# Attention and quantized feed-forward block: query and key parts and gelu values put on the partitions by transposing DMAs

**Profile.** How to read it: one execution, slowest core, us unless ns; L and a number is a source line. 1 busy time by engine, 2 the same in 40 slices (tenths; PEclk the granted TensorE clock), 3 DMA queues, 4 the chain that set the end, 5 groups by cost and what they waited for, 6 DMA issues and landing times.

```text
span 426.8 us, 7722 instructions
## 1 busy us (share of the span) xinstructions
PE 322.3 (76%) x2268; PEld 184.7 (43%) x2282; DVE 308.3 (72%) x713; ACT 250.6 (59%) x369; POOL 220.1 (52%) x395
## 2 busy tenths in 40 slices
PE   0235676679979798589878799679987997797776
PEld 0222344336634465245643465345633563354333
DVE  3998878977699668767689658976797477535442
ACT  2728457586547664567537564575647764865570
POOL 5300132544854575535754475655764576567561
PEclk9999999698999899989999699999999999999899
DMA  5999952520044202620045201530053101000001
GB/s 189 329 238 327 270 158 69 156 62 14 2 142 150 56 2 92 181 61 13 0 126 161 59 0 72 174 99 3 2 167 102 28 2 49 2 0 27 25 2 49
DMA packets 41808, 39.04 MB, mean 91 GB/s; under 512 B 4191, under 2 KB 32863, under 8 KB 41189
## 3 DMA queue, kind: packets, MB, share of 16 engines
q1 hardware_dynamic: 39086, 30.26, 24.8%
q10 hardware_dynamic: 2688, 8.39, 5.4%
HBM read 21.31 MB, written 4.19 MB: 60 GB/s over the span
## 4 chain that ended last, share of the span: by engine, by line
PE 24%; DVE 22%; POOL 19%; issue 15%; ACT 9%; SPq 4%; DMA 2%; POOLq 1%; ACTq 1%; DVEq 0%
PE ps_q L891 6%; POOL h_int L524 4%; POOL pT L571 4%; PE ps_f L975 4%; DVE neg_max L1190 4%; SPq L364 4%; ACT junk L700 3%; PE ps_f L937 3%; PE ps_s L872 2%; PE ps_f L966 2%; POOL lim_h L505 2%; PE ps_q L817 2%; DVE xn L1120 2%; POOL gain_h L499 2%; POOL inv_h L510 2%
## 5 line engine op out<-in xcount | busy, mean ns | idle before, releaser
L710 ACT ACTIVATE pT<-ps_s,exp_scale 128x768 f32<-128x768 f32 x64 | 57.6, 900 | 61.4 <-PE ps_s L873 61.3
L571 POOL TENSOR_SCALAR_AFFINE_SELECT pT<-pT 128x256 f32<-128x256 f32 x128 | 51.8, 428 | 64.2 <-ACT pT L710 61.6
L1190 DVE TENSOR_REDUCE neg_max<-ps_s 128x3 f32<-128x384 f32 x128 | 65.1, 551 | 16.7 <-PE ps_s L851 16.5
L937 PE MATMUL ps_f<-w_sign,yT 128*128 128x512 f16 x256 | 70.0, 398 | 6.2 <-ACT h L694 4.5
L975 PE MATMUL ps_f<-w_sign,hT 128*128 128x512 f16 x256 | 59.3, 379 | 5.8 <-ACT hT L726 4.7
L891 PE MATMUL ps_q<-pT,v_aug 128*64 128x256 f32 (+1 forms) x512 | 59.3, 355 | 3.9 <-POOL pT L571 3.7
L694 ACT ACTIVATE h<-ps_f,dq_y 128x512 f32<-128x512 f32 x64 | 42.4, 682 | 18.2 <-PE ps_f L941 17.9
L891 PEld LDWEIGHTS ps_q<-pT,v_aug 128*64 128x64 f32 x512 | 32.8, 143 | 27.6 <-issue 11.9
L1291 DVE TENSOR_REDUCE amax_h<-h 128x1 f32<-128x1024 f32 x32 | 38.2, 1211 | 8.4 <-ACT h L694 8.4
L846 PE MATMUL ps_s<-k_stack,q_stack 96*128 96x128 f16 x128 | 30.1, 235 | 14.4 <-DMA q_stack<-ql 7.8
L937 PEld LDWEIGHTS ps_f<-w_sign,yT 128*128 128x128 f16 x256 | 24.2, 102 | 35.9 <-ACT h L694 10.9
(11 more groups left out here) (131 smaller groups left out, 661.3 us busy)
## 6 DMA issues: line engine op xcount, KB each, us to landing
x_in<-in_x SPq DMA_DIRECT2D x8, 512.0 KB, 3.5
kT<-in_ctxT SPq DMA_DIRECT2D x8, 512.0 KB, 4.5
v_in<-in_ctx SPq DMA_DIRECT2D x8, 512.0 KB, 3.6
h<-in_w1T ACTq DMA_DIRECT2D x4, 1024.0 KB, 8.1
k_stack<-kh SPq DMA_DIRECT2D x64, 64.0 KB, 2.4
q_stack<-qh SPq DMA_DIRECT2D x64, 64.0 KB, 2.1
h<-in_w2T ACTq DMA_DIRECT2D x4, 1024.0 KB, 5.7
out_y<-y_out SPq DMA_DIRECT2D x16, 256.0 KB, 2.1
```

Source lines behind the costliest of these rows:

```text
L571: last = pool.affine_select(out=diag, in_=diag, pattern=[[0, 2], [1, P]], compare_op=ALU.is_ge, fill=0.0, base=0, channel_multiplier=-1)
L710: act.activation(pT[p % 4][:], ps_s[0][:, :, 0:CAUSAL], ACT.Exp, scale=exp_scale[b.par][:]).then_inc(exp_done, 1)
L937: pe.matmul(ps_f[k % 2][:, :], yT[:, c, t, :], w1_sign[:, c, cols], start=c == 0, stop=False)
L1190: dve.tensor_reduce(neg_max[:, :, ORDER[i]], score_bank(i)[:, 0:CAUSAL].rearrange("p (s k) -> p s k", k=P), AX.X, ALU.max, negate=True).th ...
```

**Timings so far.**

| | before |
|---|---|
| time, median of 3 runs | 431.06 us (427.05 to 439.77) |
| time of the profiled execution | 428.56 us |
| its span | 426.8 us |
| busy in the span: TensorE, weight load | 322.3 us (76%), 184.7 us (43%) |
| VectorE, ScalarE, GpSimd | 308.3 us (72%), 250.6 us (59%), 220.1 us (52%) |
| one batch in the repeating part, 234 to 281 us: TensorE, VectorE, ScalarE, GpSimd busy | 39.40, 36.49, 27.85, 27.38 us of 47 |
| DMA share in it, and from 0 to 20, 20 to 40 and 40 to 60 us | 0.26, and 0.79, 1.05, 0.77 |
| mean of one: copy of gelu values on ScalarE, on VectorE; high key part; copy of queries | 1.02, 0.69; 0.77; 0.59 us |
| first gelu transposes of that batch, its first down matmuls | start at 239.78, 246.16 us |

**Computes.**

```python
def reference(x, ctx_2048, g_xattn, g_ffn, L0_ffn_w1, L0_ffn_b1, L0_ffn_w2, L0_ffn_b2):
    x = x + jnp.tanh(g_xattn[0]) * _L0_xattn_ref(_layernorm(x, axis=-1), ctx_2048, ctx_2048)  # causal softmax, 16 heads
    x = x + jnp.tanh(g_ffn[0]) * _L0_ffn_ref(_layernorm(x, axis=-1), L0_ffn_w1, L0_ffn_b1, L0_ffn_w2, L0_ffn_b2)
    return x

def bit_linear(x, w, b, dim_in):          # used twice, 512 -> 2048, gelu, 2048 -> 512
    x_norm = simple_rms_norm(x, dim_in)
    x_q = activation_quant(x_norm)        # round to -128..127 with one scale per token
    w_q = weight_quant(w)                 # sign(w) * mean(|w|)
    return jnp.einsum('bsd,od->bso', x_q, w_q) + b
```

**Modification.** The query and key parts are now written in token order, side by side for each head, `[token, tile, head, part * 32 + channel]`, and a transposing DMA for each tile and each half of the heads (128 x 1024 float16, 256 KB) puts them on the partitions of `q_stack` and `k_stack`: 4 for the queries and 4 for the keys of a batch. TensorE's transposes of the queries, the second copy of the context (`kT`) and the 64 KB DMAs are gone; the high parts are ScalarE's, two of the three blocks in one instruction. The gelu values go by 4 more transposing DMAs a batch; since nothing takes the 1536 off now, a matmul of a constant -1536 against the column sums of the weight signs opens each down projection. The weights are loaded through four staging buffers in place of two, and the first step's order is shifted accordingly.

```diff
+            def turn(stacked, src, t, half, done):
+                heads = slice(HALF * half, HALF * half + HALF)
+                sp.dma_start_transpose(stacked[:, heads, t * P:(t + 1) * P],
+                                       src[:, t, heads, :].rearrange("p h e -> p (h e)")
+                                       ).then_inc(done[half], 16)
...
+            def move_h(f, t, half, last_step=False):
...
+                cols = slice(half * INNER // 2, (half + 1) * INNER // 2)
+                sp.dma_start_transpose(hT[t][:, 8 * half:8 * half + 8, :],
+                                       h_int[t][:, cols]).then_inc(h_moved[t][half], 16)
...
+                if attn and not (isinstance(n, int) and n == 1):
+                    turn_q(b, 0)
+                    turn_q(b, 1)
+                if not isinstance(n, int) or n >= 2:
+                    for t in range(NT):
+                        for half in range(2):
+                            move_h(n - 2, t, half)
                 if prep:
-                    load_k(sp, later, n + 1)
-                if attn:
-                    stack_q(b, 0)
-                    stack_q(b, 1)
+                    turn_k(nxt, 0)
+                    turn_k(nxt, 1)
...
             def q_high(b):
-                for half in range(2):
-                    act.wait_ge(q_turned, 2 * b.n + half + 1)
...
-                    act.activation(qh[:, 2 * half:2 * half + 2, :],
-                                   ps_q[half][:],
-                                   ACT.Copy).then_inc(qh_ready, 1)
+                act.wait_ge(xn_ready, b.n + 1)
...
+                for t in range(NT):
+                    act.activation(blocks(q_src, t, slice(0, 2)),
+                                   xn[:, t].rearrange("p (h e) -> p h e", e=HD)[:, :, None, :]
+                                   .to_broadcast((P, H, 2, HD)), ACT.Copy).then_inc(qh_ready, 1)
+
+            def k_high(b):
...
+                for t in range(NT):
+                    act.activation(blocks(k_src, t, slice(0, 3, 2)),
+                                   v_in[b.par][:, t][:, :, None, :].to_broadcast((P, H, 2, HD)),
+                                   ACT.Copy, scale=k_scale[:]).then_inc(kh_ready, 1)
...
-            def turn_h(f, t, half, last_step=False):
...
+            def down(f, t, half, k_needed=0, last_step=False):
...
+                    pe.matmul(bank, offset[:], w2_part[:], start=True, stop=False)
+                pe.wait_ge(h_moved[t][half], 16 * (f + 1))
+                for i in range(8 * half, 8 * half + 8):
+                    last = pe.matmul(bank, hT[t][:, i, :], w2_sign[:, i, :],
+                                     start=False, stop=i == NI - 1)
...
             def q_low(b):
...
+                for t in range(NT):
+                    dve.wait_ge(qh_ready, NT * b.n + t + 1)
+                    dve.tensor_tensor(q_src[:, t, :, 2 * HD:3 * HD],
+                                      xn[:, t].rearrange("p (h e) -> p h e", e=HD),
+                                      q_src[:, t, :, 0:HD], ALU.subtract).then_inc(ql_ready, 1)
```

More of the change, by code:

```diff
@@ L55 @@
 LONE = EARLY - 2
-ORDER = [4 * c + j for j in range(4) for c in range(NC)]
+ORDER = list(range(H))
+WB = 4
 K_TOP = 16.0
@@ L229, in build @@
         dq_h = sb("dq_h", [P, NT])
-        h_int = [sb(f"h_int{t}", [P, INNER], F16) for t in range(NT)]
-        hT = [sb(f"hT{t}", [P, NI, P], F16) for t in range(NT)]
+        h_int_all = sb("h_int", [P, NT, INNER], F16)
+        hT_all = sb("hT", [P, NT, NI, P], F16)
+        h_int = [h_int_all[:, t, :] for t in range(NT)]
+        hT = [hT_all[:, t] for t in range(NT)]
+        stage = [h[0][:, :], h[1][:, :], h_int_all[:].rearrange("p t n -> p (t n)").bitcast(F32),
+                 hT_all[:].rearrange("p t i q -> p (t i q)").bitcast(F32)]
+        w2_part = sb("w2_part", [P, D], F16)
+        offset = sb("offset", [P, P], F16)
         y_out = [sb(f"y_out{t}", [P, D]) for t in range(NT)]
@@ L242, in build, with block, blocks @@
         maxT_ps = ps_s[1][0:2 * H, 0, CAUSAL:512].bitcast(F16)
-        mag_ps = ps_f[0][:, 0:2]
+        mag_ps = ps_q[1][:, 1, 0:2]
         def k_all_ps(n):
-            return ps_f[0][:, 0:P] if isinstance(n, int) and n <= 2 else ps_s[1][:, 1, CAUSAL:512]
-        b1_part = [h_int[i][0:BIAS].bitcast(BF16) for i in range(2)]
+            if isinstance(n, int) and n < 3:
+                return ps_f[1][:, 0:P] if n < 2 else ps_s[1][:, 1, CAUSAL:512]
+            return ps_f[0][:, 0:P]
+        def block(src, b):
+            return src[:, :, :, b * HD:(b + 1) * HD]
+        def blocks(src, t, which):
+            return src[:, t].rearrange("p h (c e) -> p h c e", e=HD)[:, :, which, :]
         ps_o = ps_f[1][:, :].rearrange("p (t e) -> p t e", t=NT)
@@ L323, in build @@
         h_int_ready = sem("h_int_ready")
-        h_turned = sem("h_turned")
-        hT_ready = sem("hT_ready")
+        w2_summed = sem("w2_summed")
+        w2_part_ready = sem("w2_part_ready")
+        h_moved = [[sem(f"h_moved{t}{half}") for half in range(2)] for t in range(NT)]
         down_ready = sem("down_ready")
@@ L345, in load_x @@
             eng.dma_start(x_in[b.par][:], x_d[b.n]).then_inc(x_loaded[b.par], 16)
[L347 to L353, removed]
-        def _(sp):
[L355 to L381, removed]
@@ new lines, in _, with load_v, turn_q, turn_k @@
+        @engines.sync
+        def _(sp):
+            def load_v(b):
+                if not isinstance(b.n, int) or b.n >= 2:
+                    hold(sp, passed['sp'], v_ready, b.n - 1)
+                    hold(sp, passed['sp'], kl_ready, NT * (b.n - 1))
+                sp.dma_start(v_in[b.par][:], v_d[b.n]).then_inc(v_loaded[b.par], 16)
+            def turn(stacked, src, t, half, done):
[3 more added lines that the diff above has]
+                                       ).then_inc(done[half], 16)
+            def turn_q(b, half):
+                for t in range(NT):
+                    if half == 0:
+                        if t == 0 and (not isinstance(b.n, int) or b.n >= 2):
+                            hold(sp, passed['sp'], shifted_ready, PAIRS * (b.n - 1))
+                        hold(sp, passed['sp'], ql_ready, NT * b.n + t + 1)
+                        hold(sp, passed['sp'], qh_ready, NT * b.n + t + 1)
+                    turn(q_stack[b.par], q_src, t, half, q_stacked[b.par])
+            def turn_k(b, half):
+                for t in range(NT):
+                    if half == 0:
+                        if t == 0 and (not isinstance(b.n, int) or b.n >= 2):
+                            hold(sp, passed['sp'], shifted_ready, PAIRS * (b.n - 1))
+                        hold(sp, passed['sp'], kl_ready, NT * b.n + t + 1)
+                        hold(sp, passed['sp'], kh_ready, NT * b.n + t + 1)
+                    turn(k_stack[b.par], k_src, t, half, k_stacked[b.par])
@@ L402, in _ @@
-            load_v(1)
+            load_x(sp, sp.wait_ge, second)
+            load_v(second)
+            sp.wait_ge(src_made, 2)
+            for half in range(2):
+                turn_q(first, half)
+                turn_k(first, half)
             def place_b1():
+                sp.wait_ge(bias_cleared, 2)
                 sp.wait_ge(b1_split, 1)
-                for part in range(1, 3):
-                    rows = slice(3 * part, 3 * part + 3)
-                    sp.dma_start(b1_parts[rows], b1_part[part - 1][rows]).then_inc(b1_placed, 16)
+                for row in range(BIAS):
+                    sp.dma_start(b1_parts[row:row + 1, :], b1_cut[:, row // 3, :]).then_inc(b1_placed, 16)
@@ L411, in later @@
             def later(semaphore, value):
                 hold(sp, passed['sp'], semaphore, value)
+            def move_h(f, t, half, last_step=False):
+                if half == 0 and (t == 0 or last_step):
+                    later(h_first_ready, f + t + 1)
+                elif last_step:
+                    later(h_int_ready, 3 * f + t + 1)
+                else:
+                    later(h_int_ready, 3 * f + 2 * t + half)
+                cols = slice(half * INNER // 2, (half + 1) * INNER // 2)
+                sp.dma_start_transpose(hT[t][:, 8 * half:8 * half + 8, :],
+                                       h_int[t][:, cols]).then_inc(h_moved[t][half], 16)
@@ L421, in step @@
                 if not ffn:
[L422 to L431 removed]
+                    load_v(Batch(2, 1, 0))
+                    for half in range(2):
+                        turn_q(nxt, half)
+                    for half in range(2):
+                        turn_k(nxt, half)
+                    place_b1()
+                    return
+                if attn and not (isinstance(n, int) and n == 1):
[3 more added lines that the diff above has]
+                    for t in range(NT):
+                        for half in range(2):
+                            move_h(n - 2, t, half)
+                if prep:
+                    turn_k(nxt, 0)
+                    turn_k(nxt, 1)
```

(116 more changed lines are left out.)

334 lines of the change are left out of this document (126 added, 208 removed).

**Forecast.** No engine was taken as full; the order of short steps handing over to one another sets the time. 431 - 18 (repeating part) - 5 (start) + 4 (last batch) = 412 us, range 386 to 456 us.

**Outcome.** Run time went up by 3.5%.

The changed kernel takes 449.23 us (median of 5 runs, 442.35 to 452.09) against 431.06 us. Executions at a lower granted clock take some per cent longer, and ratios are formed of the fast ones alone, so that this one is 1.035, with a 95% interval of 1.028 to 1.043, and not the 1.042 of the two medians. Timed again on another chip, in the same rounds as two of the experiments, it took 450.74 us against 431.82 us, ratio 1.042 (1.036 to 1.049). The profiled execution is the fastest of the five, 442.35 us with a span of 440.2 us; it ran at a mean granted clock of 0.934, the four others at 0.888 to 0.919.

The account below looks back on a forecast made before the run.

Parts of the forecast that it names:

- 5.0 us a batch off TensorE: TensorE's in-order queue, repeating part: 2.5 + 1.1 + 0.85 + 0.55 us leave; 35 us in seven batches, about half counted, 18 us.
- The part for the queries: TensorE, each batch: the wait for normalized queries, 2.5 us, and their transposes, 1.1 us, leave its queue.
- The part for the gelu values: TensorE, each batch: two stretches on the chain for rounded gelu values, 0.85 and 0.55 us, leave its queue.
- The start, forecast 5 us shorter: Start of the kernel: loses the second copy of the context and runs four weight buffers deep, 5 us saved.
- The end, forecast 4 us longer: Last batch: nothing hides the gelu values' way; four 256 KB DMAs in two pairs, 2.1 us to land, add about 4 us.
- The way to the other side: DMA queue: twelve transposes at 4 us or more need 48 us a batch; time near 450 us; slower by over 2%: 0.29.
- The 6.4 us that were to hide the gelu transposes: Each batch: down projection starts 6.4 us after the first gelu transposes, so transposing DMAs at 2 us each, 24 us, hide.

**Why the prediction of 412 us was wrong.**

**The outcome.** The kernel became slower, 449.23 against 431.06 us. The main cause: the load of the next input tile stands behind the key transposes in the one in-order DMA queue. In the first step with a feed-forward part these wait for key parts that are written only at the end of the step before, so the load goes out at 89.84 instead of 70.76 us and TensorE, which needs gelus that stand behind this tile's queries on ScalarE, stands 10.3 us. With that load alone put ahead of the transposes the time fell from 450.74 to 440.01 us, on one chip. In the same rounds the kernel before took 431.82 us, so 8.2 us remained. In the traces of these two kernels most of it lies in the start (82.40 against 77.45 us), whose cause stays open, and in the six steps behind the first with a feed-forward part, each counted from the first rounding of the normalized tile on VectorE to the next (277.9 us at a mean granted clock of 0.92, against 274.4 at 0.96). And the gain that was forecast did not come.

**The step that failed first: 5.0 us a batch off TensorE, of which half was to reach the end, 18 us.** The work did leave TensorE; the end hardly moved. Over these six steps the profile gave 274.4 us before and 273.3 after, and four other traces with the same transposing DMAs, three of them with the load moved, gave 274.3 to 278.3. At full clock on both sides, the step that prepares the last batch takes 43.80 us before, 44.12 us in the changed kernel and 43.12 us in it with idle places filled by matmuls that nobody reads. So 5.0 us off one engine are worth at most 0.7 us a step there, not 2.6.

- The part for the queries was 3.6 us, of which 2.5 us were a mean of TensorE's wait for the normalized queries over eight batches, 19.8 us in all. 11.0 us of this wait lie in the first 31.7 us and 8.2 us in the six steps, 1.4 us a step, so the term was too large by about 1.1 us.
- What was left of it was worth nothing. ScalarE's in-order queue has the copy of the queries ahead of the fourth gelu in both kernels, 1.09 us long before and 1.99 us now, since it writes two blocks. In five of the six steps (the last has no queries to copy) this gelu starts 10.0 to 10.6 us after the first rounding before, once 14.1, and 10.5 to 10.8 us in the changed kernel; in the fourth of them the last gelu ends 16.0 and 16.2 us after it. A wait that TensorE had was also ScalarE's, and taking it off one left it on the other. This is read from the traces. With this copy left out of ScalarE the ratio was 1.011 (1.005 to 1.017), no different from the 1.013 and 1.019 with it, though six steps took 4.9 us less in the trace, at a higher clock; so the copy isn't shown to be what keeps the gain.
- The part for the gelu values, 1.4 us, was right at first: in five of the six steps the second exp starts 18.9 to 19.1 us after the rounding, where it was 19.1 to 23.5 us before. By the next rounding the gain is gone in five of the six. From the last exp to that rounding there are 11.2 to 11.4 us in five steps and 10.4 in one, against 9.9 to 10.3 before. VectorE now computes the low key parts, 1.55 us, shortly ahead of the last exp, and the step with 10.4 us has none; but the last step has none either and shows 11.3 against 10.3 us, so they can't be all of it. None of this was tried.

**The start, forecast 5 us shorter, is 5.4 us longer.** The first exp does come earlier, at 42.4 instead of 48.1 us, though TensorE waits 16.7 us for the first transposed keys. Then the first step takes 40.4 us to its first rounding instead of 29.4. The clock is not the reason: the start took 81.5 us at a mean granted clock of 0.85 in one trace of the changed kernel (the one with filled places, which lie behind the start) and 85.0 us at 0.96 in another (with the load moved). An attempt to take 4 to 7 us out of it (a weight load moved, 11 matmuls left out) left its end at 83.06 us and moved the wait to another engine. What of the new order of weights, sums and row maxima holds it stays open.

**The end, forecast 4 us longer, is 0.2 us longer** (28.70 and 28.88 us). TensorE does wait 3.0 us for a transposed gelu value in the last batch, about the forecast's price; where the rest is won back wasn't looked into.

**The way to the other side that the prediction named, a transposing DMA of 4 us or more that fills its queue, was not what happened**, though its 450 us is nearly the time measured; that the range, which reached to 456 us for its sake, holds the 449 us is luck. Each holds the queue 1.3 us and lands after 3.2 to 3.3 us; twelve need 16 us of a step of 46. Behind the start TensorE waited for transposed data once for longer than 0.5 us, the 3.0 us of the last batch. With four more transposes a batch the time was 441.5 us, against 442.25 without them. The forecast priced the queue by how full it is. What cost was its order: one load behind four transposes that were not yet allowed to run. (The 6.4 us that were to hide the gelu transposes were read too short: the first of them in that batch starts at 238.18 us, 8.0 us ahead of the down projection, and not at 239.78.)

**The clock stood in no term.** The kernel before ran at a mean granted clock of 0.944 to 0.967, the changed one in the same rounds at 0.893 to 0.924. With the load already moved, 32 matmuls a step that nobody reads, put where TensorE stands idle, took the time from 440.01 to 431.16 us and the clock of the six steps from 0.92 to 0.99. That is 8.9 us for a fuller TensorE, and level with the kernel before. It is not what the change cost by the clock: the six steps of the kernel before ran at 0.96 and might gain by filling too, which wasn't run; and at full clock the filled step is still 1.0 us shorter than the unfilled one (43.12 and 44.12 us), so the clock isn't shown to carry all of it. Of the removed transposes, 16 of the gelu values (1.7 us) stood where TensorE waits for the first two exps; none stood where it waits for the rounded tile, but there its work, done earlier now, leaves it busy 1.7 to 2.0 of 3.5 us instead of 2.4 to 2.5. The Trainium skill says in "TensorE: Matmul & The Clock Gate", Part 1, that the clock depends on how busy TensorE has been recently and has two levels, 1.2 and 2.4 GHz; the trace agrees in part: after a stretch with 0.34 us of work in 3.0 us the next one ran at 0.57 in one step and at 1.00 in the following one, and with 2.08 us of work in it at 1.00.

**What to carry to other kernels.**

Before a DMA that waits for data goes into an in-order queue, list what stands behind it and when that could have gone out: a load that waits for nothing belongs ahead of transfers that wait for a late result. Take a wait that a change removes from the repeating part, and not as the mean over the whole run. Work that leaves an engine counts only as far as no other in-order queue waits for the same thing: follow the released wait to the next engine, and look at what else stands between its instructions. And where the granted clock of a kernel is near full, ask of each matmul removed from an idle place whether it kept the clock up; the mean granted clock of before and after, beside the times, says whether to look there.

**What the runs showed of the hardware.**

- A transposing DMA of 256 KB from the core's own memory to itself held its queue 1.3 us and landed 3.3 us after its issue, in an otherwise quiet stretch; a plain store of 256 KB landed after 2.5 us. The Trainium skill says in "Advanced Engine Details and Errata", section X-Bar Transpose (TRN2), that "TRN2 transpose DMAs are as fast as regular DMAs"; to landing they were slower here, and the two don't go between the same places. At the start, under 4 MB of weight loads, one held the queue 5.7 us.
- They move data in many small packets: the queue's share of the 16 DMA engines rose from 24.8% to 41.3% with 38 MB moved instead of 30, and its packets from 39086 to 109904. Of the packets of all queues 103760 are under 512 B, before 4191.
- Useless matmuls made a kernel faster: 32 of 128 x 256 a step, 8.9 us off 440 us. With 11 matmuls left out and a weight load moved, the step behind them took 49.79 us at a granted clock of 0.85, against 47.95 us at 0.93 (in the trace of another chip).
